# An audio tower's token projection with its bias inside the product, its query weights centred on VectorE, and all engine lists in a new order

## What was changed

The left operand of a projection gets 128 rows for one batch: 64 channels, and 64 rows of 1/64 (`xc[0]` and `xc[1]` have the channels in opposite halves). The weight of the even batches (`mix[:, 0]`) holds `lin_w` over `emb + lin_b`, and that of the odd ones the same in opposite order; each is centred over its 128 columns. GpSimd adds `lin_b` and fills the rows of shares. ScalarE centres the even weight and VectorE the odd one. The third tap is made for each batch by itself, over 64 rows. VectorE centres both query weights before the one product. `ln_g`, `ln_b` and `b2` come by a broadcast DMA instead of a product with ones. The order of all lists is new.

```diff
@@ sync
             sp.dma_start(x_all[:, 0, 1:T + 1], x_pairs[0])
+            sp.dma_start(tok_w[C:, 0:D], tok_pack[0:C, D + 4:]).then_inc(landed_emb, 16)
+            sp.dma_start(lin_b[:, :], tok_pack[C:C + 1, D + 4:].broadcast_to((128, D))).then_inc(landed_bias, 16)
             sp.dma_start(x_all[:, 1, 1:T + 1], x_pairs[1])
             sp.dma_start(w_sb[:, 0:3 * D], weights[:, 0:3 * D]).then_inc(landed_w, 16)
+            sp.dma_start(rows_sb[:, :], rows.broadcast_to((H, 3 * D))).then_inc(landed_rows, 16)
@@ gpsimd
-            split_hi, split_rest, split_mid, split_low        # the bias in bf16 parts
+            def add_bias(odd):
+                pool.wait_ge(landed_bias, 16)
...
+                    pool.tensor_tensor(odd_raw[0:C, :], odd_raw[0:C, :], lin_b[0:C, :], ALU.add).then_inc(odd_biased, 1)
...
+                    pool.tensor_tensor(even_raw[C:, :], even_raw[C:, :], lin_b[C:, :], ALU.add).then_inc(even_biased, 1)
+            def fill_shares(odd, lo, hi):
+                pool.memset(xc[odd][:, lo:hi, :], 1.0 / C).then_inc(shares_filled, 1)
@@ tensor
-                    nc.tensor.matmul(dst, shares_b[:, :], cb_rows[:, :].unsqueeze(1).broadcast_to((128, 4, D)),
-                                     start=True, stop=True)
-            def project_half(k, a):
-                pe.wait_ge(conv_ready, k + 1)
-                dst = x_bank(k)[0:H, 2 * a * D:2 * (a + 1) * D]
-                last = nc.tensor.matmul(dst, xc[:, k, :].rearrange("c (p a) -> c a p", a=2)[:, a, :], lin_blk[:, :],
-                                        start=False, stop=True, skip_group_check=True)
+            def project(b):
+                k, odd = b // 2, b % 2
...
+                pe.wait_ge(conv_ready, 2 * k + 2 if k >= HB else b + 1)
+                for a in range(2):
+                    last = nc.tensor.matmul(x_tile(k, 2 * odd + a), xc[odd][:, k, :].rearrange("c (p a) -> c a p", a=2)[:, a, :],
+                                            mix[:, odd, :], start=True, stop=True)
+                last.then_inc(x_mm, 1)
             def qk_product():
-                pe.wait_ge(landed_w, 16)
-                nc.tensor.matmul(bank_s[1][:, 0:D], wq_t, wk_t, start=True, stop=True).then_inc(qk_mm, 1)
-            def qk_centre(n):                                 # two products, a ScalarE copy before each
...
+                pe.wait_ge(qk_centred, 1)
+                nc.tensor.matmul(bank_s[1][:, 0:D], qk_c[:, 0, :], qk_c[:, 1, :], start=True, stop=True).then_inc(qk_mm, 1)
...
-            keep_warm(6)
-            spread_constants()
-            project_first(0)
-            bias_row()
-            project_first(1)
-            qk_product()
-            project_bias(1)
-            project_half(1, 0)
-            qk_centre(0)
...
+            keep_warm(9)
+            wv_centre()
+            qk_product()
+            project(0)
...
+            project(7)
             turn_n1(0)
@@ scalar
+            even_mean()                                       # waits for add_bias(0)
             first_tap(1)
+            even_centre()
+            first_tap(2)
+            first_tap(3)
             squares(0)
@@ vector
-            def third_tap(k):
+            def third_tap(b):
+                k, half = b // 2, slice(b % 2 * C, b % 2 * C + C)
...
+                nc.vector.scalar_tensor_tensor(xc[b % 2][half, k, :], x_all[half, k, 2:T + 2], taps[2][half, :], mid, ALU.mult, ALU.add)\
                     .then_inc(conv_ready, 1)
+            def qk_mean():
+                dve.wait_ge(landed_w, 16)
...
             own_tap(0)
             second_tap(0)
             third_tap(0)
+            odd_mean()
+            third_tap(1)
+            qk_mean()
+            odd_centre()
+            qk_centre()
             second_tap(1)
...
```

More of the change, by code:

```diff
@@ L72, in audio_tower @@
         tok_w = sb("tok_w", [128, 2 * D + 4])
-        lin_t = tok_w[:, 0:D]
+        even_raw = tok_w[:, 0:D]
         taps = [tok_w[:, D + i:D + i + 1] for i in range(3)]
         conv_b = tok_w[:, D + 3:D + 4]
[L76 to L86, removed]
+        odd_raw = tok_w[:, D + 4:2 * D + 4]
+        lin_b = sb("lin_b", [128, D])
+        junk = sb("junk", [128, D])
+        neg_mean = sb("neg_mean", [128, 1])
+        odd_sum = sb("odd_sum", [128, 1])
+        mix = sb("mix", [128, 2, D])
         warm_l = sb("warm_l", [128, 128], BF16)
@@ L111, in audio_tower @@
         tap_a = [sb(f"tap_a{k}", [128, T]) for k in range(4)]
-        xc = sb("xc", [128, NP, T])
+        xc = [sb(f"xc{p}", [128, NP, T]) for p in range(2)]
         h_all = sb("h_all", [H, NB, 2, D])
@@ L179, in audio_tower @@
+        landed_lin, landed_bias = sem("landed_lin"), sem("landed_bias")
+        pads_zeroed, v0_ones, roots_consts, ident_zeroed, ident_ready, cen_filled, cen_ready, neg_ones_ready, token_ready = (
             sem(n) for n in ("pads_zeroed", "v0_ones", "roots_consts", "ident_zeroed", "ident_ready", "cen_filled", "cen_ready",
[L180 to L183, removed]
@@ L188, in audio_tower @@
+        qk_summed, qk_centred, qk_mm, qk_ready, wv_mm, wv_ready, w1_mm, w1_ready = (
+            sem(n) for n in ("qk_summed", "qk_centred", "qk_mm", "qk_ready", "wv_mm", "wv_ready", "w1_mm", "w1_ready"))
         tap0_ready, own_tap_ready, tap1_ready, conv_ready, x_mm, xvar_ready, ve_x_ready, root_x_ready, ve_1_ready, root_1_ready, ve_ready, root_ready, ve2_ready, root2_ready = (
@@ L324, in _ @@
                       allow_small_or_imprecise_dtypes=True).then_inc(token_ready, 1)
+            pool.affine_select(out=cen[:, :], in_=cen[:, :], compare_op=ALU.not_equal, fill=1.0 - 1.0 / D,
+                               base=0, pattern=[[-1, 128]], channel_multiplier=1).then_inc(cen_ready, 1)
+            fill_shares(0, 1, 2)
+            fill_shares(1, 1, 2)
+            add_bias(0)
+            add_bias(1)
+            pool.wait_ge(odd_biased, 1)
+            fill_shares(0, 2, 4)
+            fill_shares(1, 2, 4)
+            fill_shares(0, 4, NP)
+            fill_shares(1, 4, NP)
             head_root_x(0, 0, 2)
-            split_hi()
-            split_rest()
-            split_mid()
             head_root_x(0, 1, 2)
-            split_low()
+            head_root_x(1)
             head_root_1(0)
-            head_root_x(1)
+            mask(0)
             head_root_1(1)
             head_root_x(2)
-            mask(0)
             head_root_1(2)
+            mask(1)
             add_beta(2)
@@ L372, in keep_warm @@
                                      start=True, stop=True)
-            def project_bias(k):
-                dst = x_bank(k)[0:H, :].rearrange("p (a d) -> p a d", d=D)
+            def project(b):
+                k, odd = b // 2, b % 2
                 before = (0, 0, 1, 0, 4, 6, 10, 12)[k]
-                if before:
+                if before and not odd:
                     pe.wait_ge(x_scaled, before)
-                if k == 1:
-                    nc.tensor.matmul(dst, mean_w[:, 0:H], emb_c[:, :].unsqueeze(1).broadcast_to((128, 4, D)),
-                                     start=True, stop=True)
[L383 to L386, removed]
-                        pe.wait_ge(conv_ready, k + 1)
-                    nc.tensor.matmul(dst, shares_b[:, :], cb_rows[:, :].unsqueeze(1).broadcast_to((128, 4, D)),
-                                     start=True, stop=True)
@@ L406, in bias_row @@
[L406 to L419 removed]
+                if k == 0:
+                    pe.wait_ge(shares_first, odd + 1)
@@ L437, in row_sums @@
                     .then_inc(sums_mm, 1)
-            def project_first(b):
-                if b == 0:
-                    pe.wait_ge(mean_w_ready, 2)
-                    pe.wait_ge(emb_centred, 1)
-                dst = (bank_x[0], bank_nt)[b][0:H, 0:2 * D].rearrange("p (a d) -> p a d", a=2)
-                half, cols = slice(b * C, (b + 1) * C), slice(b * D, (b + 1) * D)
-                nc.tensor.matmul(dst, mean_w[:, 0:H], emb_c[:, :].unsqueeze(1).broadcast_to((128, 2, D)),
-                                 start=True, stop=True)
-                pe.wait_ge(lin_ready, b + 1)
-                pe.wait_ge(conv_ready, 1)
-                xc_0 = xc[:, 0, :].rearrange("c (p a) -> c a p", a=2)
-                for a in range(2):
-                    last = nc.tensor.matmul(dst[:, a, :], xc_0[half, a, :], lin_blk[half, cols], start=False, stop=True, skip_group_check=True)
-                last.then_inc(x_mm, 1)
             def turn_n1(b):
@@ L602, in _ @@
             values(3)
+            project(10)
             turn_n1(4)
             attend(0)
+            project(11)
+            queries(4)
+            turn_a(1)
+            values(4)
             scores(3)
-            turn_a(1)
-            queries(4)
             turn_n1(5)
-            values(4)
             turn_a(2)
             attend(1)
-            scores(4)
             queries(5)
             values(5)
+            scores(4)
             turn_n1(6)
-            turn_a(3)
             attend(2)
```

(278 more changed lines are left out.)

235 lines of the change are left out of this document (95 added, 140 removed).

## The program it belongs to

```python
x_sp = depthwise_conv3(x, conv_w) + conv_b                 # (16, 64, 250)
x_mixed = einsum('btc,dc->btd', swap(x_sp), lin_w) + lin_b + emb.mean(axis=0)
h = layernorm(x_mixed) * ln_g + ln_b                       # (16, 250, 128)
n = layernorm(h)
QK = (n @ kernel[0]) @ (n @ kernel[1]).T                   # per batch, 250 x 250
c0 = argmin(QK.sum(axis=2)[0])
A = softmax(QK / 8); A[:, c0, :] = 0
h = h + A @ (n @ kernel[2])
n = layernorm(h)                                           # (16, 250, 128)
out = h + gelu(n @ tril(W1).T + b1) @ tril(W2).T + b2
```

## Baseline

| | before |
|---|---|
| median of 3 runs | 98.31 us (94.73 to 99.02) |
| span of the profiled execution | 96.6 us |
| PE busy | 91.3 us (94%) |
| DVE busy | 73.2 us (76%) |
| ACT busy | 70.9 us (73%) |
| POOL busy | 49.0 us (51%) |
| share of PE in the chain that ended last | 90% |

### Its profile

The page is one execution under the profiler, slowest core; times in us unless marked ns, Lnnn a source line. Parts: engine busy times, 40 slices in busy tenths (PEclk is TensorE's granted clock), DMA queues, the critical chain, the costliest instruction groups (busy, mean ns, idle before and its releaser), DMA issues.

```text
span 96.6 us, 2024 instructions
## 1 busy us (share of the span) xinstructions
PE 91.3 (94%) x568; PEld 76.6 (79%) x568; DVE 73.2 (76%) x291; ACT 70.9 (73%) x220; POOL 49.0 (51%) x77
## 2 busy tenths in 40 slices
PE   5999999899999999999999999999999999999950
PEld 1346667498999999999999999999998779695930
DVE  4433792999789999959999789969988195988550
ACT  2775519999799999978988894889695976635410
POOL 7004764958644557363953997547004806128700
PEclk9999999999999999999999999999999999999998
DMA  2990000000000000000000000000000003047364
GB/s 20 271 303 22 0 0 0 0 7 0 0 0 7 0 0 0 0 10 0 0 3 0 0 3 0 7 0 0 0 0 0 7 0 104 2 136 223 89 161 143
DMA packets 3845, 3.67 MB, mean 38 GB/s; under 512 B 425, under 2 KB 3834, under 8 KB 3834
## 3 DMA queue, kind: packets, MB, share of 16 engines
q1 hardware_dynamic: 3482, 3.23, 11.9%
q10 hardware_dynamic: 352, 0.30, 1.0%
HBM read 1.49 MB, written 2.05 MB: 37 GB/s over the span
## 4 chain that ended last, share of the span: by engine, by line
PE 90%; ACT 2%; POOL 2%; DVE 1%; issue 1%; DVEq 0%; POOLq 0%
PE bank_o L522 15%; PE bank_s L497 14%; PE bank_at L509 7%; PE bank_pv L482 7%; PE bank_pv L473 7%; PE bank_s L558 6%; PE bank_x L395 5%; PE bank_nt L548 4%; PE bank_nt L462 4%; PE bank_x L536 4%; PE bank_pv L548 3%; PE bank_pv L371 3%; PE bank_x L381 2%; PE bank_at L404 2%; ACT squared L727 1%; PE bank_x L445 1%
## 5 line engine op out<-in xcount | busy, mean ns | idle before, releaser
L522 PE MATMUL bank_o<-pv,at_sb 125*125 125x129 f32 x128 | 16.8, 273 | 0.0
L522 PEld LDWEIGHTS bank_o<-pv,at_sb 125*125 125x125 f32 x128 | 15.7, 187 | 0.6 <-issue 0.5
L497 PE MATMUL bank_s<-n1t,pv 128*125 128x250 f32 x64 | 16.1, 374 | 0.0
L815 ACT ACTIVATE a<-bank_s,neg_max 125x250 f32<-125x250 f32 x32 | 13.3, 477 | 2.3 <-DVE neg_max L1064 2.3
L823 ACT ACTIVATE at_sb<-bank_at 125x500 f32<-125x500 f32 x16 | 9.5, 595 | 3.3 <-PE bank_at L509 2.7
L497 PEld LDWEIGHTS bank_s<-n1t,pv 128*125 128x125 f32 x64 | 10.8, 187 | 0.8
L1064 DVE TENSOR_REDUCE neg_max<-bank_s 125x2 f32<-125x500 f32 x16 | 10.6, 665 | 0.2
L299 POOL TENSOR_TENSOR hb_all<-h_all,rows_sb 125x512 f32<-125x512 f32 (+1 forms) x9 | 10.4, 1168 | 0.8 <-DVE h_all L1075 0.8
L293 POOL TENSOR_TENSOR h_all<-h_all,rows_sb 125x512 f32<-125x512 f32 x6 | 7.6, 1272 | 6.1 <-DVE h_all L1038 6.1
L1075 DVE SCALAR_TENSOR_TENSOR h_all<-bank_o,rinv_keep,h_all 125x128 f32<-125x128 f32 x32 | 9.8, 347 | 0.6
L473 PE MATMUL bank_pv<-n1t,qk_w 128*128 128x250 f32 x32 | 9.5, 378 | 0.3 <-ACT n1t L800 0.3
(11 more groups left out here) (140 smaller groups left out, 200.5 us busy)
## 6 DMA issues: line engine op xcount, KB each, us to landing
out_dram<-hb_all SPq DMA_DIRECT2D x7, 224.0 KB
x_all<-x_dram SPq DMA_DIRECT2D x8, 125.0 KB, 3.2
w_sb<-weights_dram SPq DMA_DIRECT2D x1, 192.0 KB, 3.9
out_dram<-hb_all SPq DMA_DIRECT2D x6, 26.0 KB
tok_w<-tok_dram ACTq DMA_DIRECT2D x1, 130.0 KB, 3.0
w_sb<-weights_dram SPq DMA_DIRECT2D x1, 128.5 KB, 3.4
out_dram<-hb_all ACTq DMA_DIRECT2D x1, 112.0 KB
out_dram<-hb_all SPq DMA_DIRECT2D x1, 112.0 KB
```

The source lines that it names most:

```text
L497: last = nc.tensor.matmul(s_ps[b % 2][:, a, :], p_sb(b)[:, a * H:(a + 1) * H], n1t[b % 2][:, :], start=True, stop=True)
L522: last = nc.tensor.matmul(o_ps[:, a, 0:DV], at_sb[:, c, a * H:(a + 1) * H], v_sb(b, c), start=(c == 0), stop=(c == 1))
L815: last = nc.scalar.activation(a_sb[b % 2][:, a, :], s_ps[b % 2][:, a, :], ACT.Exp, bias=neg_max[b % 2][:, a:a + 1])
```

## Measured

New time over old: 1.049, so slower.

| | before | after |
|---|---|---|
| median of 20 runs | 98.22 us (94.61 to 99.33) | 100.16 us (98.74 to 101.67) |
| undisturbed runs, after to before | | 1.049 (95% interval 1.046 to 1.053) |
| span, and own time of the profiled execution | 96.6 us, none given | 97.4 us, 99.11 us |
| PE / DVE / ACT / POOL busy | 91.3 / 73.2 / 70.9 / 49.0 us | 87.8 / 78.7 / 69.1 / 51.8 us |
| share of PE in the chain that ended last | 90% | 72% |

The change made the kernel slower. The times of the kernel before lie in two groups, 5 runs at 94.6 to 94.7 us and 15 at 97.9 to 99.3 us; the ratio compares the lower group with the changed kernel's faster runs, while the trace before is of the upper group and the trace after of a faster run. TensorE's busy time fell by 3.5 us and the span rose by 0.8 us.

The account below looks back on a forecast made before the run. The prediction took TensorE to set the end from 13.4 us and waits to limit the gain at the start. Its terms, 1.5 + 1.3 - 0.3 = 2.5 us off 98.3 us and a little more, gave 95.4 us, range 92.0 to 98.6.

Parts of the forecast that it names:

- TensorE sets the end from about 13.4 us on; the start is bound by the order of its small products.: Whole kernel: TensorE busy for 78.95 of 79.6 us from 13.4 to 93 us; before that, small products, mostly dropped, bind it.
- Bias products of four pairs leave the full stretch, 1.5 us.: Full stretch, pairs 4 to 7: only the bf16 bias products leave TensorE, taking 1.5 us off the end.
- The first projection ends 1 to 2 us later.: Start: the first projection waits for query weights, their VectorE centring, two more loads and a GpSimd addition; 1 to 2 us later.
- The second batch's transpose comes 1.3 us earlier.: Start: counted through VectorE's list, the transpose from which TensorE was full (18.82 us before) comes about 1.3 us earlier.
- The added taps in the full stretch take back 0.3 us.: Full stretch: four more third taps on VectorE, 1.8 us, make TensorE wait anew and cost 0.3 us of the gain.
- Nine warm-up products may bring fast columns earlier.: Start: nine warm-up products may make TensorE's columns fast earlier, for a little more gain than the 2.5 us sum.
- The strongest way to the other side: Start: TensorE starved twice, columns slow beyond 15 us, VectorE late; costs 2 us more, end at 99 us; slower given 0.11.

## Afterwards

### Why the prediction was wrong

The prediction was 95.4 us, faster; measured were 100.16 us at the median, against 98.22 us before, and a ratio of 1.049. The main cause is the start. The change takes products off TensorE and puts work and waits on VectorE, ScalarE, GpSimd and the loads, and these now decide when TensorE gets its full stream of work. That moment, the second batch's transpose, came at 18.82 us before and at 19.37 us after. Nine more warm-up products, which made TensorE's columns fast from 6.9 us on, left it at 19.33 us in the changed kernel. In the kernel before the start was a chain of TensorE products up to 14.6 us (then ScalarE and GpSimd), and so it gains from fast columns: its transpose came at 18.82 and 19.35 us where they turned fast at about 13.9 and 15.5 us, and at 16.66 us with six more warm-up products, where all four runs took 95.5 to 96.4 us.

- *TensorE sets the end from about 13.4 us on; the start is bound by the order of its small products.* That was right of the kernel before. What didn't follow is that taking them away shortens the start: another chain stood close behind.
- *Bias products of four pairs leave the full stretch, 1.5 us.* This term was mis-sized. I took 0.379 us, the time from a product's issue to its end, where the chain of waits gives 0.21 us for its turn on TensorE; and two products of 256 columns have become four of 128. A pair went from 1.08 to 0.92 us at best, 0.4 us in all for four pairs. From the second batch's transpose to the end of the last product it took 74.3 us before and 73.85 us after, and one value product of 0.44 us had moved ahead of that mark; so of about 0.85 us of products that left this stretch, 0.4 us was used up otherwise.
- *The first projection ends 1 to 2 us later.* It ended at 10.05 us instead of 7.79 us, 2.3 us later. Ahead of it stood the load of the bias, a GpSimd addition, ScalarE's table load of 1.28 us, which now waits for that addition, and the query product.
- *The second batch's transpose comes 1.3 us earlier.* This is the step that failed: it came 0.55 us later. My count took VectorE's list at its busy times. It left out that the third x pair lands at 9.60 us behind 0.25 MB more of loads, that ScalarE has the first taps of that pair ahead of the squares of the first batch, and that on VectorE six third taps, of three pairs, stand ahead of the scaling of the first batch, where two had stood before. No single wait was the loss. With the third x pair at least 2 us earlier and ScalarE's table loaded ahead, the transpose came at 19.51 us, since slow TensorE columns then held the same point; with fast columns alone it came at 19.33 us; with both, 18.51 us. With one third tap for a pair instead of two, on top of both and of the end's old order, it came at 17.82 us and the time fell from 97.23 to 96.22 us; half the rows had taken the same 0.47 to 0.48 us. Without the bias's load and additions that kernel's transpose came 0.47 us earlier and its time fell by 0.06 us only.
- *The added taps in the full stretch take back 0.3 us.* The direction was right. In the kernel without the bias additions a lead of 0.47 us shrank to 0.13 us, most of it at the last pair's third taps.
- *Nine warm-up products may bring fast columns earlier.* They did not: TensorE stood idle three times between 5.6 and 13.4 us, and its columns were slow until about 17 us.
- *The end* wasn't in the prediction at all. From the end of the last product to the end of the span it took 4.2 us instead of 3.5, as the last results came together and their stores were issued one behind the other. With the end's old order alone it was 3.2 us, and the best runs took 98.2 us instead of 98.7.

Between the two traces the start costs 0.55 us, the full stretch gives 0.5 us back and the end costs 0.7 us, which is the 0.8 us between the spans. The ratio compares faster runs of before, with spans of 92.9 us against 97.4 us, and of those there is no trace. If their start alone differs from that of the kernel with 12 warm-up products (span 94.4 us, transpose at 16.66 us), their transpose stood at 15.2 us, an estimate; the start then costs 4.2 of the 4.5 us. That sum closes because 15.2 us was worked out from the spans, so it is an argument and not a test of it. With filled gaps, an early table, late rows and the old end the changed kernel took 97.23 us.

The strongest way to the other side, as the prediction put it, was close to what happened: starved TensorE, columns slow beyond 15 us, VectorE holding the early batches, 99 us. Not all of it was a cause: with the gaps filled and the columns fast the start was no shorter. I had given it too little weight, as I had costed each link's busy time and not where the next link would wait.

Not settled: how the rest of the start, from 17.8 us with single taps to about 15.2 us, splits between VectorE's query centring, the bias's way, the x loads and the rows' broadcast; and why 11 of the changed kernel's 20 runs took 100.2 to 101.7 us. A trace of such a run of the kernel with only the end's old order (99.98 us) has the granted clock at 0.50 from 16 to 22 us and the transpose at 20.89 us; the changed kernel itself has no trace of one.

### What to carry to other kernels

When products leave a full engine, write down the next chain with its landings and list places before crediting the gain. It can be as long as the old one and deaf to what had made the old one fast. An edit that gains nothing alone may have met a second wait of about the same length: here fast columns moved the start by 0.04 us alone and early x loads not forward at all, and both together moved it by 0.86 us. Cost a pipelined product by the time that it holds the chain of waits (0.21 us here), not by its mean duration (0.379 us). Two VectorE operations of half the rows took twice the time of one over all rows.

### What the runs showed of the hardware

- When the columns turn fast can move a kernel by some us: 12 instead of 6 warm-up products that nobody waits for moved the kernel before from 98.2 us at the median to 95.9 us. That its runs at 94.6 to 94.7 us also come from this is likely, but no trace shows one. The Trainium skill, "TensorE: Matmul & The Clock Gate" (What's actually happening), says that the point of transition differs between runs of one kernel; the traces agree, with about 13.9 and 15.5 us for the same program.
- Columns can fall back too. In the changed kernel with the old end, eight products took 1.19 us at 13.68 us and 2.07 us at 15.89 us, with 1.02 us of idle time ahead; the granted clock was 0.92 from 14 to 16 us and 0.50 from 16 to 22 us. It can also read 1.00 while the columns are slow, as in the start of the kernel before (0.43 us for 512 bf16 columns).
- ScalarE's table load took 1.28 us and stood behind the wait of the first activation for GpSimd (5.95 us); with an activation on early data put first it ran at 2.73 us and was out of the way. The Trainium skill, "ScalarE: Activation LUTs" (What ACT_TABLE_LOAD costs), gives 1283 ns; the trace agrees.
- VectorE slowed down beside GpSimd. The row for 81.62 us after shows a multiplication of two SBUF tensors of 512 columns at 1.76 us while GpSimd added two such tensors for 1.28 us; alone it took 0.68 us. It stood in the chain of waits (1.68 us), and TensorE waited 0.25 us for it. The Trainium skill, "GPSIMD Engine Reference" (8. Key points), says that the two share their SBUF interfaces, and names VectorE's operations on two SBUF inputs; the trace agrees.

```profile
81.55 1.28 POOL L295 TENSOR_TENSOR hb_all<-h_all,rows_sb 125x512 f32<-125x512 f32 x1
81.62 1.76 DVE L1048 TENSOR_TENSOR n<-h_all,root 125x512 f32<-125x512 f32 x1
```
